# Graph attention and mixture of experts on one core: operand conversion by DMA, and three steps of the routing moved

## The diff under test

Three things. In attention the high part of `g` is converted from f32 to f16 by a DMA that GpSimd issues, not by ScalarE; for that `g` is laid out as three whole parts, so that TensorE reads the high and low part of a tile as two pieces. `HARD` of every fourth head has 5 tiles and not 6, and some of the copies and folds are put one or two tiles later. In routing, `shares` comes two steps earlier, and `rows` comes behind the addition of block 0's sums. The first gathered tile is turned, and its weights are split, two steps earlier.

```diff
-HARD = [[2, 5, 7, 10, 12, 14], [2, 5, 8, 11, 14], [2, 5, 8, 11, 14], [2, 5, 8, 11, 14]]
+HARD = [[2, 5, 8, 11, 14], [2, 5, 8, 11, 14], [2, 5, 8, 11, 14], [2, 5, 8, 11, 14]]
-HIGH_EVEN_AT, COPY_LATER_AT, COPY_FIRST_AT, HIGH_AT = 1, 2, 4, 6
-OPERAND_AT, FOLD_LATER_AT, LOW_EVEN_AT, FOLD_FIRST_AT, COUNTS_AT, LOW_AT = 1, 4, 5, 7, 8, 11
+HIGH_EVEN_AT, COPY_LATER_AT, COPY_FIRST_AT, HIGH_AT = 1, 3, 5, 6
+OPERAND_AT, LOW_EVEN_AT, FOLD_LATER_AT, FOLD_FIRST_AT, COUNTS_AT, LOW_AT = 1, 4, 6, 8, 9, 11
+FIRST_TURN = FIRST_BLOCK * FC - 2
-BEST_AT, RANKS_AT, EXPS_AT, COUNT_AT, SHARES_AT, ROWS_AT = 3, 7, 7, 9, 10, FC
+BEST_AT, RANKS_AT, EXPS_AT, COUNT_AT, SHARES_AT, ROWS_AT = 3, 7, 7, 9, 8, FC
...
+    def gpsimd(pool):
+        for h in range(H):
+            wait_from(pool, first_summed, h - 1)
+            pool.wait_ge(weighted, (h + 1) * 4)
+            pool.dma_start(g[h % 2][:, 0], g32[:]).then_inc(high_ready, 16)
...
-        def high_part(h):
-            act.wait_ge(weighted, (h + 1) * 4)
-            act.activation(g[h % 2][:, :, 0:GW], g32[:], ACT.Copy).then_inc(high_ready, 1)
...
-            dve.wait_ge(high_ready, h + 1)
-            dve.tensor_tensor(g[q][:, :, GW:2 * GW], g32[:], g[q][:, :, 0:GW], ALU.subtract).then_inc(low_ready, 1)
+            dve.wait_ge(high_ready, 16 * (h + 1))
+            dve.tensor_tensor(g[q][:, 1], g32[:], g[q][:, 0], ALU.subtract).then_inc(low_ready, 1)
...
+                out = out.rearrange("p (s c) -> p s c", s=2)
                 of_pick = pe.matmul(out, pick[j % RING][:, t * P:(t + 1) * P].bitcast(F8),
-                                    operands[:, j, 0:2 * GW],
+                                    operands[:, 0:2, j],
...
(TensorE, and in the same way ScalarE and VectorE)
-            if isinstance(i, int) and i == FIRST_BLOCK - 1:
-                turn(0, 0, 0)
+                if now == ("D", FIRST_TURN - 1):
+                    turn(0, 0, 0)
...
(VectorE)
-                    if u in (ROWS_AT, ROWS_AT + 1):
-                        rows(u - ROWS_AT)
...
                 if now and now[0] == "D" and now[1] % FC == FC - 1:
                     add_shared(now[1] // FC, used)
+                if now and now[0] == "D" and now[1] + 1 in (ROWS_AT, ROWS_AT + 1):
+                    rows(now[1] + 1 - ROWS_AT)
+                if now == ("G", FIRST_TURN):
+                    for h in range(2):
+                        split_gu(0, 0, h)
...
-            keep["g"] = [asb(f"g{q}", [P, T, G_COLS], F16) for q in range(2)]
+            keep["g"] = [asb(f"g{q}", [P, 3, T, GW], F16) for q in range(2)]
```

More of the change, by code:

```diff
@@ L11 @@
 GW = 2 * (DH + 1)
-G_COLS = 3 * GW
 PER_BANK = 3
@@ L664, in split_out @@
             act.activation(keep["wr"][0][:], keep["wr_raw"][:], ACT.Copy, scale=WS).then_inc(out_high, 1)
-        high_part(0)
         for h in range(H):
@@ L681, in scalar @@
                     copy_first(h - 1)
-                if n == HIGH_AT and h + 1 < H:
-                    high_part(h + 1)
                 if h == 0 and n < T - FINISH_LATE:
@@ L714, in low_part @@
             q = h % 2
-            dve.wait_ge(high_ready, h + 1)
-            dve.tensor_tensor(g[q][:, :, GW:2 * GW], g32[:], g[q][:, :, 0:GW], ALU.subtract).then_inc(low_ready, 1)
+            dve.wait_ge(high_ready, 16 * (h + 1))
+            dve.tensor_tensor(g[q][:, 1], g32[:], g[q][:, 0], ALU.subtract).then_inc(low_ready, 1)
             dve.wait_ge(low_ready, h + 1)
-            dve.tensor_scalar(g[q][:, :, 2 * GW:3 * GW].rearrange("p t (s c) -> p t s c", s=2),
-                              g[q][:, :, 0:2 * GW].rearrange("p t (s c) -> p t s c", s=2)[:, :, :, DH + 1:GW],
+            dve.tensor_scalar(g[q][:, 2].rearrange("p t (s c) -> p t s c", s=2),
+                              g[q][:, 0:2, :, DH + 1:GW].rearrange("p s t c -> p t s c"),
                               -1.0, None, ALU.mult).then_inc(g_ready, 1)
@@ L882, in weigh @@
                 r, out = place(h, t)
+                out = out.rearrange("p (s c) -> p s c", s=2)
                 of_pick = pe.matmul(out, pick[j % RING][:, t * P:(t + 1) * P].bitcast(F8),
-                                    operands[:, j, 0:2 * GW],
+                                    operands[:, 0:2, j],
                                     start=(j == 0 and r == 0), stop=False, skip_group_check=True)
-                of_mask = pe.matmul(out.rearrange("p (s c) -> p s c", s=2)[:, :, DH + 1:GW],
+                of_mask = pe.matmul(out[:, :, DH + 1:GW],
                                     mask[:, j, t * P:(t + 1) * P],
-                                    operands[:, j, 2 * GW:3 * GW].rearrange("p (s c) -> p s c", s=2),
+                                    operands[:, 2, j].rearrange("p (s c) -> p s c", s=2),
                                     start=False, stop=(j == T - 1), skip_group_check=True)
@@ L926, in tensor @@
                 finish_laters(h, True)
-    return sync, scalar, vector, tensor
+    return sync, scalar, vector, tensor, gpsimd
 def output_projection(nc, ctx, sem, io, dram, keep):
@@ L1559, in body @@
                         act.activation(sgate[:], logits[:, :, E], ACT.Exp, scale=-1.0).then_inc(exps_out, 1)
[L1560 to L1563, removed]
+                if now == ("G", FIRST_TURN):
+                    for h in range(2):
+                        split_gu(0, 0, 0, h)
+                    copy_rows(0)
         all_blocks(act, body)
@@ L1761, in body @@
                     add_shared(now[1] // FC, used)
-            if isinstance(i, int) and i == FIRST_BLOCK - 1:
-                for h in range(2):
-                    split_gu(0, 0, h)
+                if now and now[0] == "D" and now[1] + 1 in (ROWS_AT, ROWS_AT + 1):
+                    rows(now[1] + 1 - ROWS_AT)
+                if now == ("G", FIRST_TURN):
+                    for h in range(2):
+                        split_gu(0, 0, h)
             if final:
@@ L1871, in _ @@
             operands[1](pool)
+            heads[4](pool)
             feeding[1](pool)
```

## The computation

```python
def _L0_gnn_ref(x, adj, W_seq, a1, a2, W_out, b_out):      # N = 2048, H = 16, DH = 32
    seq = (x @ W_seq).reshape(N, H, DH)
    score1 = jnp.einsum('nhd,d->hn', seq, a1)
    score2 = jnp.einsum('nhd,d->hn', seq, a2)
    scores = score1[:, :, None] + score2[:, None, :]
    scores = jax.nn.leaky_relu(scores, negative_slope=ALPHA)
    scores = scores + (1.0 - adj)[None, :, :] * MASK_VAL
    attn = jax.nn.softmax(scores, axis=-1)
    hidden = jnp.einsum('hij,jhd->ihd', attn, seq).reshape(N, D_IN)
    return jax.nn.elu(hidden @ W_out + b_out)
...
def _L0_ffn_ref(...):                                      # 16 experts, top 2, shared width 1408
    shared = jax.nn.silu(x @ shared_w_gate.T) * (x @ shared_w_up.T) @ shared_w_down.T
    shared = shared * jax.nn.sigmoid(x @ shared_gate_w.T)
    probs = jax.nn.softmax((x @ gate_w.T).astype(jnp.float32), axis=-1)
    rw, sel = jax.lax.top_k(probs, TOP_K)
    rw = rw / rw.sum(axis=-1, keepdims=True)
    combine = jnp.zeros((N, NUM_EXPERTS), x.dtype).at[jnp.arange(N)[:, None], sel].set(rw)
    g, h = jnp.split(jnp.einsum('nd,edf->nef', x, w_gate_up), 2, axis=-1)
    return jnp.einsum('nef,efd,ne->nd', jax.nn.silu(g) * h, w_down, combine) + shared
...
x = x + _L0_gnn_ref(_layernorm(x, axis=-1), adj, ...)
x = x + _L0_ffn_ref(_layernorm(x, axis=-1)[None], ...)[0]
```

## Baseline

| | |
|---|---|
| measured, median of 3 runs | 1083.44 us (1082.95 to 1086.87) |
| profiled execution, its own time | 1083.76 us |
| its span in the trace | 1082.0 us |
| busy: TensorE matmul | 1036.5 us, 96% |
| busy: VectorE | 849.6 us, 79% |
| busy: ScalarE | 688.4 us, 64% |
| busy: GpSimd | 119.3 us, 11% |

### Its profile

The page is one execution under the profiler, slowest core; times in us unless marked ns, Lnnn a source line. Parts: engine busy times, 40 slices in busy tenths (PEclk is TensorE's granted clock), DMA queues, the critical chain, the costliest instruction groups (busy, mean ns, idle before and its releaser), DMA issues.

```text
span 1082.0 us, 33857 instructions
## 1 busy us (share of the span) xinstructions
PE 1036.5 (96%) x14604; PEld 871.3 (81%) x14604; DVE 849.6 (79%) x1457; ACT 688.4 (64%) x728; POOL 119.3 (11%) x180
## 2 busy tenths in 40 slices
PE   4998989999999999999898999999999999999998
PEld 4867989999999999984566777787777787777776
DVE  5759799999999999969978657667667667665575
ACT  3739789999999999957632035655655555563000
POOL 4000000000000000001100011121121121110740
PEclk9988989999999999999989999999999999999999
DMA  9960112231131113119771137777777777778761
GB/s 259 108 157 1 42 41 80 74 88 42 42 80 42 47 75 80 42 30 296 187 240 53 67 92 247 250 245 233 246 238 234 237 249 242 240 223 285 223 196 49
DMA packets 97893, 159.65 MB, mean 148 GB/s; under 512 B 38720, under 2 KB 38720, under 8 KB 95680
## 3 DMA queue, kind: packets, MB, share of 16 engines
q1 hardware_dynamic: 89520, 133.88, 38.4%
q0 software_dynamic: 8224, 23.60, 10.3%
HBM read 140.55 MB, written 21.10 MB: 149 GB/s over the span
## 4 chain that ended last, share of the span: by engine, by line
PE 64%; DVE 20%; ACT 9%; issue 5%; DMA 1%; DVEq 0%; SPq 0%; POOL 0%; POOLq 0%
PE p_gate_up L1408 19%; PE p_expert_gate_up L1408 10%; PE p_down L1432 9%; PE acc_later L883 6%; ACT over L674 6%; PE p_expert_down L1408 5%; PE acc_later L886 4%; DVE own L784 3%; PE acc_first L883 3%; DVE pick L806 2%; PE p_b L265 2%; PE p_x_turned L1443 2%; DVE pick L811 1%; PE acc_first L886 1%; PE p_a L265 1%
## 5 line engine op out<-in xcount | busy, mean ns | idle before, releaser
L674 ACT ACTIVATE over<-a_row,neg_b 128x2048 int8<-128x2048 f32 x172 | 332.5, 2000 | 0.0
L1408 PE MATMUL p_gate_up<-x_parts,w_shared_parts 128*128 128x256 f16 x2112 | 247.6, 274 | 1.2 <-issue 1.1
L883 PE MATMUL acc_later<-g,pick 128*128 128x132 f16 x2560 | 236.7, 222 | 3.5 <-DVE pick L806 3.5
L883 PEld LDWEIGHTS acc_later<-g,pick 128*128 128x128 fp8e4 x2560 | 234.0, 99 | 3.7 <-DVE pick L806 3.7
L1408 PEld LDWEIGHTS p_gate_up<-x_parts,w_shared_parts 128*128 128x128 f16 x2112 | 206.1, 98 | 38.0 <-issue 2.4
L886 PE MATMUL acc_later<-g,mask 128*128 128x66 f16 x2560 | 236.3, 197 | 0.0
L886 PEld LDWEIGHTS acc_later<-g,mask 128*128 128x128 fp8e4 x2560 | 233.4, 98 | 0.0
L1551 ACT ACTIVATE silu<-p_gate_up 128x256 f32<-128x256 f32 x88 | 33.7, 384 | 190.5 <-PE p_gate_up L1408 190.5
L883 PE MATMUL acc_first<-g,pick 128*128 128x132 f16 x1536 | 146.7, 223 | 4.8 <-DVE pick L806 3.0
L883 PEld LDWEIGHTS acc_first<-g,pick 128*128 128x128 fp8e4 x1536 | 141.3, 100 | 7.8 <-DVE pick L806 4.7
L886 PE MATMUL acc_first<-g,mask 128*128 128x66 f16 x1536 | 145.7, 198 | 0.0
(11 more groups left out here) (201 smaller groups left out, 1275.3 us busy)
## 6 DMA issues: line engine op xcount, KB each, us to landing
w_raw<-in_w_gate_up SPq DMA_DIRECT2D x43, 1024.0 KB, 5.9
w_raw<-in_w_down SPq DMA_DIRECT2D x42, 512.0 KB, 5.6
a_row<-a_rows SPq DMA_DIRECT2D x16, 1024.0 KB, 4.7
y_rows<-y_out SPq DMA_DIRECT2D x40, 256.0 KB, 5.9
w_raw<-in_w_shared SPq DMA_DIRECT2D x11, 768.0 KB, 6.5
x<-in_x SPq DMA_DIRECT2D x8, 1024.0 KB, 8.7
mask<-in_adj_t POOLq DMA_DIRECT2D x16, 256.0 KB, 20.1
xn_rows<-rows SPq DMA_DIRECT2D x16, 256.0 KB, 2.7
```

The costliest lines, as they stand in the source:

```text
L674: act.activation(over[o % OVER][:], a_row[h % 2][:], ACT.Sign, scale=-1.0, bias=keep["neg_b"][:, h * T + j:h * T + j + 1]).then_inc(over_r ...
L883: of_pick = pe.matmul(out, pick[j % RING][:, t * P:(t + 1) * P].bitcast(F8), operands[:, j, 0:2 * GW], start=(j == 0 and r == 0), stop=Fal ...
L1408: mm = pe.matmul(out_ap, lhs(a, c), rhs(b, c), start=(n == 0), stop=(n == 3 * count - 1))
```

## Measured

The edit saved 1.5% of the run time.

The changed kernel took 1066.12 us (median of 4 runs, 1063.64 to 1066.94) against 1083.2 us before: ratio 0.9845, 95% interval 0.9829 to 0.9862. That is 17 us less where 11 were forecast, and just under the forecast range. The profiled spans are 1061.6 and 1082.0 us, 20.4 us apart: the profiled execution of the changed kernel was its fastest (1063.64 us), so differences read from the two traces are a few us larger than those of the medians.

What follows compares the result with a forecast made beforehand. It took three nearly level engines, TensorE tightest, to bound attention and TensorE to bound feed-forward. Gains of 9 + 3 - 1 = 11 us gave 1072.5 us, range 1067 to 1079 us.

Steps and rivals of the forecast that it cites:

- 3 - 1 = 2 us: Attention: 3 us gained by shrinking TensorE's waits, less 1 us for the converting transfer in head 0.
- the routing moves are worth about 9 us: Feed-forward, TensorE's path: two stalls with the slow matmul groups behind them go, 4.9 us and 4.2 us.
- faster feeding can return at most about 8 us in attention: Attention: TensorE is tightest, with only 3.5 and 4.8 us idle ahead of its matmuls with `g`.
- the relief of ScalarE and VectorE is worth 3 us: Attention: less ScalarE and VectorE work only shrinks TensorE's waits, given 3 us, mostly in heads 0 and 1.
- the wait of head 0 costs 1 us: Attention head 0: transfer has only some 6 us of room and another load fills the queues; 1 us off.
- the transfer hides in 12 us of room: Steady attention heads: issue plus landing of 4 to 7 us fits between `g32` finished and VectorE's read.
- one comparison more for ScalarE in four heads is a cost, one fewer for VectorE a gain: Attention, four heads: ScalarE gains comparisons of 2.0 us, 8 us in all; VectorE loses 1.27 us each, 5 us.
- the other side: Attention: transfer needing some 15 us stalls VectorE about 3 us per head, giving 1117 us; slower by over 0.5%: 0.05.

## Afterwards

### Why the prediction was right on feed-forward and too low on attention

**Main cause.** Of the 17 us, 8.4 us came from the routing steps, done alone (1082.85 to 1074.45 us). The other 8 to 9 us came from attention, for which the forecast had 3 - 1 = 2 us. There two limits lay almost on top of each other and the change moved both. The new storage of `g` cut the time from one pick matmul to the next from 90.7 to 89.2 ns (4096 pairs, 6.3 us), and the feeding side (conversion by transfer and the order of work around it) was relieved enough to keep up. By the traces, storage alone shortened attention by 2.6 us (387.7 to 385.1), everything but the storage by 5.6 us (to 382.0), and both together by 11.4 us (to 376.3), 3.2 us more than the sum of the two. Each of these is one execution. By the medians the three are 2.3, 4.3 and 8.3 us, and there the excess of 1.7 us is not clear of the scatter. It rests on the single heads, where it recurs: in the steady stretch the storage alone left three of four heads as they were (23.5, 23.4 and 23.9 us), the feeding alone brought them to 23.2 us, and both together to 22.83 us.

**Step: the routing moves are worth about 9 us. Right.** Done alone they gave 8.4 us (ratio 0.9927, 0.9911 to 0.9944). Both stalls of TensorE went, 3.4 us for the addition to `x` and 2.4 us for the first expert weights, and so did the slow groups behind them: 24 matmuls of gate and up took 2.62 us instead of 4.11, and the first expert group 2.68 instead of 4.47. Those of 4.11 and 4.47 us had been at a lower granted clock. The windows before show it (us and count of TensorE matmul and weight load, VectorE, ScalarE, GpSimd, then granted clock, DMA share, GB/s):

```profile
590.00:594.70 4.70, 1.33 (x13) 0.95 (x10) 4.36 (x14) 0.38 (x1) 0.00 (x0) 1.00 0.84 261
594.70:600.50 5.80, 5.74 (x31) 3.87 (x32) 2.70 (x11) 0.00 (x0) 0.00 (x0) 0.71 0.89 331
...
636.70:641.30 4.60, 4.52 (x52) 4.55 (x53) 0.00 (x0) 0.02 (x1) 0.79 (x1) 0.63 0.59 144
```

TensorE was busy for 1.33 of 4.7 us, and in the next window the mean clock was 0.71, part of it at 1.2 GHz. The Trainium skill, page "TensorE: Matmul & The Clock Gate", section "What's actually happening", says that the gate follows how busy the array is; these rows agree. After the change the clock is 1.00 there. In this trace the two stalls cost their length and 0.4 to 0.8 times as much again (4.9 us for 3.4, and 4.2 us for 2.4). It need not be so: in one run with the feed-forward of before, changed only in where the negated part of `g` is kept, the same two waits of 3.4 and 2.4 us were followed by a clock of 1.00, and the first expert group took 2.84 us, not 4.47.

**Step: faster feeding can return at most about 8 us in attention, and the rest of attention stays as it is. This is the step that failed.** It took the matmuls as fixed and so put the new storage at nothing, without a reason. What could have warned of it is that the diff also moves where TensorE reads: with the storage alone changed, the same matmuls ran 1.5 ns per pair faster. With the old storage kept, the rest of the change stayed under the 8 us (5.6 us by the trace, 4.3 us by the medians). But the idle time ahead of the matmuls, 8.3 us, was not the whole room either, and it fell by 1.3 us only. Attention took 387.7 us where 4096 pairs at 90.7 ns need 371.6: 16.1 us over, part of it in two stretches at 1.2 GHz (mean clock 0.86 at 91 to 115 us and 0.87 at 139 to 163 us). After the change 11.0 us are left.

**Step: the relief of ScalarE and VectorE is worth 3 us, the wait of head 0 costs 1 us. Too small.** With the old storage all other changes of attention gave 5.6 us in the trace: 3.5 us in heads 0 to 2 (81.8 to 78.2), as forecast in place, and 2.1 us in the 13 steady heads, one of which took 24.88 us in this trace and the others mostly 23.2. The 3.5 us are not owed to the conversion or to the sixth tile of `HARD` alone: with the conversion put back on ScalarE heads 0 to 2 took 78.6 us, and with six tiles put back 78.1, against 77.9 in the changed kernel. What is left is the later place of the copies and folds, which was not run alone. A cost of the transfer in head 0 does not show: the first matmul with `g` started at 90.7 us against 91.0. With the new storage the relief in the steady heads is worth more, since TensorE then needs only 22.83 us for a head. With the conversion put back on ScalarE, ScalarE is busy in 256 of 256 us, a steady head takes 23.42 us, and the kernel 1069.96 instead of 1066.12 us.

**Step: the transfer hides in 12 us of room. Right.** It landed in 3.8 us (median, 8.9 at most), and VectorE waited 2.2 us for it in all. The stalls of 3 us in each head, by which the time would have ended on the other side, did not come.

**Step: one comparison more for ScalarE in four heads is a cost, one fewer for VectorE a gain.** Neither shows in the time: with six tiles put back the kernel took 1065.15 us against 1066.12. In its trace three heads are 0.8 to 0.9 us longer, which is within the scatter of the whole.

**What stays open.** Why the places of the parts matter. Before, the pair took 91.0, 91.3, 89.1 and 91.7 ns for tiles whose number leaves 0, 1, 2 and 3 when divided by four. A tile then began every 396 bytes. The Trainium skill, page "SBUF — State Buffer", section "Door 1: The DMA port swizzle", says that SBUF is read in lines of 16 bytes and that each step to a new line costs; a pattern that repeats every four tiles of 396 bytes agrees with a unit of 16 bytes. But in three parts, with tiles every 132 bytes, the position against such lines changes from tile to tile just as much, and the pair takes 89.2 ns for all; with the negated part alone moved away it is 89.2, 89.0, 89.6 and 88.9. So a line of 16 bytes alone does not explain it, and a padded storage was not tried. The starts in the traces say where the time goes: before, in the tiles of some 91 ns, the mask matmul (66 columns) holds the next one off for 34 ns and the pick matmul (132 columns) for 57 ns; in the tiles of 89.1 ns and in three parts it is 29 and 60 ns. Nor was it separated how much of the feeding relief is the order of copies and folds.

### What to carry to other kernels

When three engines are level, price a change that touches two of them as a whole, not by parts: the faster one alone gives most of its gain to waits, and only both together give it back. Compare single steps that recur (here heads) where the total is within the scatter of the runs. Where a diff changes the address or spacing of matmul operands, don't take the old pace of the matmuls for granted; read it as the count of matmuls in a window that is fully busy at full clock, not as the mean duration. Where the rows show a lower clock behind a stall, charge the stall with the slow group behind it, but know that one trace here had the stalls without it.

### What was not expected of the hardware

- The pace of matmuls with 132 and 66 columns depends on where their moving operand lies: 90.7 ns for a pair with high, low and negated parts side by side, 89.2 ns with the negated part apart or all three apart, in every trace with either form, whatever engine or transfer wrote the operand.
- A transfer within SBUF from f32 to f16 of 264 KB written took 3.8 us from issue to landing in long rows, and 4.8 us when written in pieces of 264 bytes, while VectorE and ScalarE were nearly fully busy.
- The clock did not always fall behind the same stall: behind waits of 3.4 and 2.4 us the windows had a mean clock of 0.71 and 0.63 in the trace of before, and 1.00 and 1.00 in that with the negated part apart, whose feed-forward program is the same.
- An engine over its limit shows it late: with the conversion back on ScalarE, heads 3 and 4 still took 22.83 us and heads 6 to 14 some 23.4 us, as the comparisons run ahead of their use at first.
